# Context normalisation by variance, power and one multiply, key rounding on ScalarE, and value sums in pairs of chunks

### What does this kernel compute?

```python
q_in = _layernorm(decoder_hidden, gamma, beta)
kv_in = _layernorm(encoder_output, gamma, beta)      # 32 x 1500 x 128
q = q_in @ Wqkv[:D_MODEL].T
k = kv_in @ Wqkv[D_MODEL:2 * D_MODEL].T
v = kv_in @ Wqkv[2 * D_MODEL:].T
... # 16 heads of 8
q = _rope(q, cos[:L_q], sin[:L_q])
k = _rope(k, cos[:L_kv], sin[:L_kv])
scores = jnp.einsum('bhqd,bhkd->bhqk', q, k) * SCALE
scores = scores + _temporal_bias(L_q, L_kv)[None, None, :, :]
attn = jax.nn.softmax(scores, axis=-1)
attended = jnp.einsum('bhqk,bhkd->bhqd', attn, v)
```

### Which lines change?

- The inverse deviation is made on GpSimd alone, from the two halves of the statistics, in six small operations and one power of -0.5; the aggregation, the bit-level guess and the Newton steps go.
- The mean is no longer subtracted from the context: it is taken out of the key and value weights, once, before the loop (with two matmuls by a matrix of ones). The factor of the square root of 128 goes into these weights too.
- The context is multiplied by its inverse deviation in one VectorE operation on all 12 chunks, after the last maximum and before the maxima are combined. For the first sequence GpSimd does it. ScalarE's scalings go.
- Of the keys, GpSimd adds the halves once, ScalarE rounds the sum by a copy, and GpSimd subtracts.
- TensorE does the value sums of two chunks together, after the scores of each even chunk.
- In chunk 10 the transfer of the negated maxima is issued after that of the bias, not ahead of it.

```diff
-CONTEXT_ARRAYS = ("stats", "mv", "half", "bits", "newton", "rstd", "shift")
-CONTEXT_SIGNALS = ("stats_made", "var_made", "guess_made", "rstd_made", "xn_made")
-
-
-def guess(dve, at, n, step):
-
-    half, bits = at["half"][:], at["bits"][:]
-    if step == 0:
-        dve.tensor_scalar(half, at["mv"][:, :, 1], EPS_LN, 0.5, ALU.add, ALU.mult).then_inc(at["guess_made"], 1)
-        return
-    dve.wait_ge(at["guess_made"], 3 * n + step)
-    if step == 1:
-        dve.tensor_scalar(bits, half.bitcast(I32), 1, None, ALU.logical_shift_right).then_inc(at["guess_made"], 1)
-    else:
-        dve.tensor_scalar(at["rstd"][:].bitcast(I32), bits, -1.0, float(0x5ef759df), ALU.mult, ALU.add)\
-           .then_inc(at["guess_made"], 1)
+CONTEXT_ARRAYS = ("stats", "spread", "square", "rstd")
+CONTEXT_SIGNALS = ("stats_made", "rstd_made", "xn_made")
 
 
 def inverse_deviation(pool, at, n):
 
-    y, a, shift, half = at["rstd"][:], at["newton"][:], at["shift"][:], at["half"][:]
-    zero, one_half = at["whole"][:, 0, :], at["whole"][:, 1, :]
-    pool.wait_ge(at["guess_made"], 3 * (n + 1))
-    for step in range(RSTD_STEPS):
+    stats, d, v, rstd = at["stats"], at["spread"][:], at["square"][:], at["rstd"][:]
+    wide, tiny, power = (at["whole"][:, m, :] for m in range(3))
+    pool.wait_ge(at["stats_made"], NC * (n + 1))
+    steps = ((d, stats[:, :, 1], stats[:, :, 4], ALU.subtract), (d, d, d, ALU.mult), (d, d, wide, ALU.mult),
+             (v, stats[:, :, 2], stats[:, :, 5], ALU.add), (d, d, tiny, ALU.add), (v, v, d, ALU.add))
+    for step, (out, in0, in1, op) in enumerate(steps):
         if step:
-            pool.wait_ge(at["rstd_made"], RSTD_STEPS * n + step)
-        out, in0, in1, op = {
-            0: (a, y, y, ALU.mult), 1: (a, a, half, ALU.mult), 2: (a, one_half, a, ALU.subtract),
-            3: (y, y, a, ALU.mult)}[step % 4] if step < 4 * NEWTON else {
-            0: (a, at["mv"][:, :, 0], y, ALU.mult), 1: (shift, zero, a, ALU.subtract)}[step - 4 * NEWTON]
+            pool.wait_ge(at["rstd_made"], (RSTD_STEPS + 1) * n + step)
         pool.tensor_tensor(out, in0, in1, op).then_inc(at["rstd_made"], 1)
+    pool.wait_ge(at["rstd_made"], (RSTD_STEPS + 1) * n + RSTD_STEPS)
+    pool.tensor_tensor(rstd, v, power, ALU.pow).then_inc(at["rstd_made"], 1)
+
+
+def normalise(eng, at, n, half):
+
+    eng.wait_ge(at["rstd_made"], (RSTD_STEPS + 1) * (n + 1))
+    x = at["xin"][:, half, :, :]
+    eng.tensor_tensor(x, x, strided(at["rstd"][:], [[1, NC], [0, D]]), ALU.mult).then_inc(at["xn_made"], 1)
...
+
+            pe.wait_ge(w_scaled, 2)
+            for n, name in enumerate(("xk", "xv")):
+                mm = pe.matmul(psum[:, 2, n * D:(n + 1) * D], C("ones"), prep[name][:], start=True, stop=True)
+            mm.then_inc(sum_made, 1)
...
-            act.wait_ge(start["rstd_made"], RSTD_STEPS)
-            for c in range(NC):
-                at = start["xin"][:, 0, c, :]
-                act.activation(at, at, ACT.Identity, bias=start["shift"][:, c:c + 1],
-                               scale=start["rstd"][:, c:c + 1]).then_inc(start["xn_made"], 1)
...
-            for name in ("xq", "xqp", "xk", "xkp", "xv"):
+            for name in ("xk", "xv"):
+                dve.tensor_scalar(prep[name][:], W(name), W("gamma"), float(D) ** 0.5, ALU.mult, ALU.mult)\
+                   .then_inc(w_scaled, 1)
+            for name in ("xq", "xqp"):
                 own.mark(dve.tensor_scalar(prep[name][:], W(name), W("gamma"), None, ALU.mult))
...
+            dve.wait_ge(sum_made, 1)
+            for n, name in enumerate(("xk", "xv")):
+                own.mark(dve.scalar_tensor_tensor(out=prep[name][:], in0=psum[:, 2, n * D:(n + 1) * D], scalar=-1.0 / D,
+                                                  in1=prep[name][:], op0=ALU.mult, op1=ALU.add))
...
-            dve.wait_ge(start["stats_made"], NC)
-            for c in range(NC):
-                dve.bn_aggr(start["mv"][:, c, :], start["stats"][:, c, :]).then_inc(start["var_made"], 1)
-            dve.wait_ge(start["var_made"], NC)
-            for step in range(3):
-                guess(dve, start, 0, step)
...
-            pool.memset(start["whole"][:, 0, :], 0.0).then_inc(whole_made, 1)
-            pool.memset(start["whole"][:, 1, :], 1.5).then_inc(whole_made, 1)
+            for m, value in enumerate((D / 4, D * EPS_LN, -0.5)):
+                pool.memset(start["whole"][:, m, :], value).then_inc(whole_made, 1)
...
             inverse_deviation(pool, start, 0)
+            normalise(pool, start, 0, 0)
...
-        STATS_AT = (4, 6, 8, 10, 12, 14, 16)
-        GUESS_AT = (17, 18, 19)
+        STATS_AT = (4, 6, 8, 10, 12, 14)
...
-                    if c == NC - 2 and live(i, p + 1):
-                        negated_maxima(i, p + 1)
-
                     if live(i, p) and (c + QC < NC or live(i, p + 2)):
                         sp.wait_ge(s_made, NC * seq(i, p) + c + 1)
                         bias(p, (c + QC) % NC)
+                    if c == NC - 2 and live(i, p + 1):
+                        negated_maxima(i, p + 1)
...
-                    pe.wait_ge(xn_made, NC * (seq(i, n) + 1))
+                    pe.wait_ge(xn_made, seq(i, n) + 1)
...
-                        values(i, p - 1, NC - 1)
-                    if c > 0 and live(i, p):
-                        values(i, p, c - 1)
+                        for last in (NC - 2, NC - 1):
+                            values(i, p - 1, last)
+                    if c > 0 and c % 2 == 0 and live(i, p):
+                        for done in (c - 2, c - 1):
+                            values(i, p, done)
...
+            def rounded(i, n, r):
+
+                act.wait_ge(k_sum, NB * seq(i, n) + r + 1)
+                if r == 0:
+                    positive(act, stack_got[n % 2], 16 * 3 * NG * pair(i, n))
+                    positive(act, g_made, NB * NMX * (seq(i, n) - 1))
+                act.copy(khi[:, n % 2, r * KB:(r + 1) * KB], kt[:, r, 0, :]).then_inc(k_hi, 1)
+
...
-                    n, step = (p + 3, c - 9) if c >= 9 else (p + 2, c + 3)
-                    if step < NC // 2 and later(i, n):
-                        act.wait_ge(rstd_made, RSTD_STEPS * (seq(i, n) + 1))
-                        for t in (2 * step, 2 * step + 1):
-                            at = xin[:, n % 2, t, :]
-                            act.activation(at, at, ACT.Identity, bias=shift[:, t:t + 1], scale=rstd[:, t:t + 1])\
-                               .then_inc(xn_made, 1)
+                    if c == 10 and live(i, p + 2):
+                        rounded(i, p + 2, 0)
+                    if c in (0, 2) and live(i, p + 1):
+                        rounded(i, p + 1, 1 + c // 2)
...
-                    if step is not None and step < NC // 2:
+                        positive(dve, rstd_made, (RSTD_STEPS + 1) * seq(i, n))
+                    if step is not None:
                         for c in (2 * step, 2 * step + 1):
                             dve.bn_stats(stats[:, c, :], xin[:, n % 2, c, :]).then_inc(stats_made, 1)
-                    if step:
-                        for c in (2 * step - 2, 2 * step - 1):
-                            dve.bn_aggr(mv[:, c, :], stats[:, c, :]).then_inc(var_made, 1)
-                    if later(i, n) and j in GUESS_AT:
-                        step = GUESS_AT.index(j)
-                        if step == 0:
-
-                            dve.wait_ge(var_made, NC * (seq(i, n) + 1))
-                            positive(dve, xn_made, NC * seq(i, n))
-                        guess(dve, start, seq(i, n), step)
+                if later(i, p + 3):
+                    normalise(dve, start, seq(i, p + 3), (p + 3) % 2)
                 n = p + 1
...
-                        positive(dve, k_sum, NB * seq(i, n) + r - 2)
+                        positive(dve, k_split, NB * seq(i, n) + r - 2)
...
-                    for r in range(NB):
-                        cols = slice(r * KB, (r + 1) * KB)
-                        t = kt[:, r, :, :]
-                        pool.wait_ge(k_turned, NB * seq(i, n) + r + 1)
-                        if r == 0:
-
-                            positive(pool, stack_got[n % 2], 16 * 3 * NG * pair(i, n))
-                            positive(pool, g_made, NB * NMX * (seq(i, n) - 1))
-                        positive(pool, k_split, NB * seq(i, n) + r)
-                        pool.tensor_tensor(khi[:, n % 2, cols], t[:, 0, :], t[:, 1, :], ALU.add).then_inc(k_hi, 1)
-                        pool.tensor_tensor(k32[:], t[:, 0, :], t[:, 1, :], ALU.add).then_inc(k_sum, 1)
-                        pool.wait_ge(k_hi, NB * seq(i, n) + r + 1)
-                        pool.wait_ge(k_sum, NB * seq(i, n) + r + 1)
-                        pool.tensor_tensor(klo[:, n % 2, cols], k32[:], khi[:, n % 2, cols].bitcast(F32),
-                                           ALU.subtract).then_inc(k_split, 1)
+                    for r in range(NB + 1):
+                        if r < NB:
```

(56 more changed lines are left out.)

### Where does the old version spend its time?

How to read it: one execution, slowest core, us unless ns; L and a number is a source line. 1 busy time by engine, 2 the same in 40 slices (tenths; PEclk the granted TensorE clock), 3 DMA queues, 4 the chain that set the end, 5 groups by cost and what they waited for, 6 DMA issues and landing times. The chain is left out here.

```text
span 1280.4 us, 33097 instructions
## 1 busy us (share of the span) xinstructions
PE 1005.7 (79%) x10840; PEld 712.9 (56%) x10840; DVE 973.9 (76%) x2479; ACT 696.6 (54%) x1138; POOL 790.3 (62%) x942
## 2 busy tenths in 40 slices
PE   3467327999999999999999999999999997830570
PEld 3215214666666666666666666666666665830450
DVE  4887848899898989988998889989898981470014
ACT  2334123666667766676766667766667755220332
POOL 2253038687788887788787778887788870107241
PEclk8789667999999999999999989999999999855695
DMA  6100044666666667665667766666766553901103
GB/s 195 48 1 1 35 112 107 146 164 170 172 166 147 154 160 168 174 169 146 154 164 172 174 150 152 154 156 167 178 169 149 131 142 97 336 0 33 40 28 95
DMA packets 97354, 168.94 MB, mean 132 GB/s; under 512 B 49994, under 2 KB 69242, under 8 KB 96792
## 3 DMA queue, kind: packets, MB, share of 16 engines
q1 hardware_dynamic: 95640, 165.98, 51.7%
q0 software_dynamic: 1664, 2.31, 0.6%
HBM read 80.89 MB, written 13.95 MB: 74 GB/s over the span
## 5 line engine op out<-in xcount | busy, mean ns | idle before, releaser
L894 DVE TENSOR_REDUCE b_mx<-psum 128x1 f32<-128x500 f32 x672 | 434.4, 668 | 52.4 <-PE psum L801 51.3
L848 ACT ACTIVATE b_prob<-psum 125x896 f32<-125x896 f32 x384 | 352.3, 917 | 90.6 <-PE psum L749 81.2
L801 PE MATMUL psum<-b_khi,b_qmax 128*128 128x500 f32 x672 | 312.3, 471 | 11.0 <-DVE b_mx L894 6.9
L749 PE MATMUL psum<-b_qstack,b_stack 123*125 123x224 f32 x1536 | 247.2, 284 | 47.7 <-DMA b_qstack<-bias_nodes 28.6
L749 PEld LDWEIGHTS psum<-b_qstack,b_stack 123*125 123x125 f32 x1536 | 217.7, 191 | 79.6 <-DMA b_qstack<-bias_nodes 35.9
L734 PE MATMUL psum<-b_prob,cross_vx 125*32 125x112 f32 x6144 | 229.1, 267 | 0.7 <-ACT b_prob L848 0.5
L734 PEld LDWEIGHTS psum<-b_prob,cross_vx 125*32 125x32 f32 x6144 | 135.6, 110 | 131.6 <-issue 125.5
L801 PEld LDWEIGHTS psum<-b_khi,b_qmax 128*128 128x128 f32 x672 | 129.4, 193 | 74.9 <-issue 40.8
L859 ACT ACTIVATE xin<-xin,ctx_shift,ctx_rstd 125x128 f32<-125x128 f32 x372 | 161.6, 486 | 6.0 <-POOL ctx_shift L186 6.0
L962 POOL TENSOR_TENSOR b_qstack<-b_qs,ct 96x896 fp32r<-96x896 f32 x96 | 158.5, 1677 | 0.0
L985 POOL TENSOR_TENSOR b_klo<-b_k,b_khi 128x500 fp32r<-128x500 f32 x96 | 129.3, 1347 | 14.1 <-POOL b_k L982 0.5
(11 more groups left out here) (207 smaller groups left out, 1148.5 us busy)
## 6 DMA issues: line engine op xcount, KB each, us to landing
b_stack<-b_khi SPq DMA_DIRECT2D x256, 187.5 KB, 3.3
b_qstack<-bias_nodes SPq DMA_DIRECT2D x384, 91.0 KB
b_stack<-b_klo SPq DMA_DIRECT2D x128, 187.5 KB, 3.6
xin<-ctx_in SPq DMA_DIRECT2D x32, 672.0 KB
c_w<-w SPq DMA_DIRECT2D x2, 2048.0 KB, 11.8
o_sums<-b_o SPq DMA_DIRECT2D x32, 112.0 KB, 2.4
c_o<-o_sums SPq DMA_DIRECT2D x4, 896.0 KB, 7.6
b_qs<-xq_split SPq DMA_DIRECT2D x96, 28.0 KB, 1.7
```

The source lines that it names most:

```text
L749: mm = pe.matmul(psum[0:CH, 2 * (c % 2) + g // 2, GC * (g % 2):GC * (g % 2 + 1)], stack[0:97 + 2 * HAT, n % 2, g, c * CH:(c + 1) * CH], qs ...
L801: pe.matmul(psum[:, BK[j % 2], 0:KB], qmax[:, n % 2, :, :].rearrange("p h q -> p (h q)")[:, m * 128:(m + 1) * 128], khi[:, n % 2, r * KB:( ...
L848: act.activation(prob[:, c % 3, :].rearrange("p (a c) -> p a c", a=2), psum[0:CH, 2 * (c % 2):2 * (c % 2) + 2, 0:HALF], ACT.Exp).then_inc( ...
L894: dve.tensor_reduce(mx[:, j % NMX, j // NMX:j // NMX + 1], psum[:, BK[j % 2], 0:KB], AX.X, ALU.max).then_inc(g_red, 1)
```

### How long did it take before?

| | |
|---|---|
| median of 3 runs | 1285.74 us (1283.4 to 1286.65) |
| profiled execution | 1282.31 us, span 1280.4 us |
| PE busy | 1005.7 us (79%) |
| DVE busy | 973.9 us (76%) |
| POOL busy | 790.3 us (62%) |
| ACT busy | 696.6 us (54%) |

### What happened to the run time?

Change in run time: +4.7%.

The changed kernel takes 1341.53 us (median of 4 runs, 1337.29 to 1350.31) against 1284.57 us for the kernel before, run beside it: a ratio of 1.047 (95% interval 1.0426 to 1.0515). It is slower by about 57 us.

What follows compares the result with a forecast made beforehand. TensorE, busy 548.6 of 580 us, was taken to bound the loop, with VectorE where it holds TensorE up. Net -0.3 us a period, about -9 us in 32, and -3 us before the loop gave 1274 us (1246 to 1304).

Steps and rivals of the forecast that it cites:

- up to +0.4 us: Key stage: the row of negated maxima leaves after a bias transfer, costing at most 0.4 us a period.
- The value sums in pairs: More time for the exponential and six fewer changes between scores and sums: about -0.4 us a period.
- way to slower: Slow multiply or power on strided operands, and odd chunks without sums waiting for maxima: +0.8 us a period, about 1312 us.
- The rest: Forecast parts besides pairs and row, including the multiply, one collision less and work before the loop: about 12 us gained.
- its estimate: VectorE's 1,536-element multiply between the last maximum and the key rotation: about 1.8 to 2.3 us.
- The collision spared: Key rotation: with two GpSimd operations a third, one slowed VectorE multiply less, -0.8 us a period.
- The 3 us forecast ahead of the loop: Before the loop, aggregation and guesses go: -3 us.
- The prediction's premise: In the loop TensorE is nearly full, so time moves only where it idles or VectorE holds it up.

### Why was the prediction wrong?

The prediction was 1274 us (1246 to 1304); the kernel takes 1341.5. Below, a period is one of the loop's 32 sequences, the key stage is its part from the first product of the next keys to the first product of the row maxima, and the maxima stage is the rest.

- **The main cause is the later transfer of the row of negated maxima.** With that order alone put back the changed kernel took 1290.0 us, so it costs 51 us, 1.6 us a period. TensorE waited 48.1 us for the row instead of 9.7 and then worked at a lower granted clock (0.96 on the mean, 0.50 after a wait of 1.69 us); with the waits filled by extra matmuls the clock was 1.00 and the time 1321.8 us. The prediction had this term, "up to +0.4 us" a period for leaving after a bias transfer: the mechanism right, the size a quarter of what it was. It counted only the bias transfer ahead of the row and missed that the row then also waits until the scores of chunk 10 are done: in two periods whose keys begin at the same place (623.8 us) it left at 629.4, before the change at 627.3. The clock was left out altogether.
- **The value sums in pairs** were put down as a gain of about 0.4 us a period. They cost 14 to 15 us: with the row early, 1290.0 us with pairs and 1276.1 with single sums; on the kernel before, 1297.1 with pairs against 1282.5. The gain in the key stage is real (9.65 to 9.27 us), but the maxima stage grew from 17.46 to 18.22 us, with 50.5 us of waits for VectorE's maxima on TensorE's weight loads where there were 10.4 (between 420 and 1000 us). That these waits make up the cost is not shown: with the maxima dealt out anew they fell to 30.5 us and the stage took 18.54. The prediction named such waits in its way to slower, together with a slow multiply or power, at 0.8 us a period; pairs alone cost about 0.45.
- **The rest** (variance and power, centred weights, multiply on VectorE, rounding on ScalarE) gains 6.5 us, 1276.1 against 1282.5; about 12 were forecast. The multiply took 1.75 us, at the low end of its estimate. The collision spared between VectorE's rotation and GpSimd was forecast at 0.8 us a period. With GpSimd's third key operation put back, in the kernel with the row early and single sums, that kernel took 1294.3 us and not 1276.1, which is 0.57 us a period, and the mean rotation multiply 1244 ns, not 1036. That run gives GpSimd more work as well, so that all of the 0.57 is collision is not shown. The Trainium skill ("SBUF — State Buffer", "SBUF: two separate sides") says that a VectorE operation with two inputs in SBUF and a GpSimd operation that reads it shut each other out of a shared pair of ports; the rotation beside GpSimd (1.73 us, against 0.74 alone) agrees. The 3 us forecast ahead of the loop are not to be seen: the first scores start at 218.0 us, before at 216.7, and in runs of other versions with the same work ahead of the loop they start anywhere from 214.8 to 225.1.
- **The prediction's premise, that time moves only "where TensorE idles or VectorE holds it up"**, did not ask for which transfers TensorE idles in the key stage. With the row and the sums as before and the scaling on ScalarE, so that VectorE has no multiply, the kernel got slower (1301.6 us and not 1276.1), and the waits for bias grew from 17.6 to 113.7 us. The next context (750 KB) shares the stage with the bias and the row. With it sent after the stage, and its statistics taken three maxima later, the same kernel took 1257.6 us; the key stage shrank from 10.59 to 8.19 us and the maxima stage grew from 17.44 to 18.47.

What stays open: the exact shares of wait and clock in the 51 us (about 20 came back when the waits were filled, and the other 32 fit a key stage that is 0.95 us longer a period); why the later row alone costs only 29 us on the kernel before (1313.5 us), where the rows say that it took the place of waits for bias; and what it is that pairs cost.

### What carries over to other kernels?

When a change swaps two transfers in an in-order queue, price the one that goes second by its new release (here a wait on another chunk's scores) and by how soon its reader runs dry, not by the length of the transfer ahead of it. A wait of TensorE can also cost behind its end, where the granted clock falls. Where several engines and transfers meet in one stage, taking work off an engine can make it slower; look for the transfer that all the others stand behind, and move that one out.

### What did the runs show of the hardware?

- A wait of 1.69 us, in a loop that is otherwise nearly full, was followed by windows of 2 us at a granted clock of 0.81, 0.50 and 0.84. The clock fell after 15 of 24 such waits (1.68 to 2.62 us each), and after none of 18 shorter ones (0.28 to 1.46 us) in the kernel with the row early. Twelve throwaway matmuls in each wait kept it at 1.00 and made the kernel 20 us faster.
- A transfer of one row of 3.5 KB took a median of 0.74 us to issue on SyncE; three of them held its line for 2.35 us in the period shown.
- The sums of two chunks back to back took TensorE 0.45 us a chunk, from their start to that of the next work; alone they took 0.52.
- A power on GpSimd took 2.28 us for 125 x 12 elements, about ten times an add of the same shape (0.21 us).
